# A two-layer retention tower with eight experts: feed-forward groups interleaved on TensorE, one tile fewer, and expert weights split early and kept in DRAM as two parts

## The chip, the cores and the metric

The kernel runs on one core of a Trainium2 chip. The metric is the device time of one execution in microseconds (us). TensorE is called PE, VectorE DVE, ScalarE ACT, GpSimd POOL, SyncE SP.

## The reference, cut to what matters

The input is cut into 128 sequences of 46 patches (5888 tokens of 256 features). Two retention layers follow, then one layer in which each token goes to the best two of eight experts, weighted by its probabilities.

```python
h = tok(x, W, b, gamma, beta)                      # [128, 46, 256], layer-normed
for i in range(2):                                 # retention layer on layernorm(h)
    xn = layer_norm(x); q, k, v = xpos(xn @ Wq), xpos(xn @ Wk), xn @ Wv
    y = group_norm((q @ k.T * decay) @ v)
    x = silu(xn @ Wg) * y @ Wo + x
    x = gelu(layer_norm(x) @ ffn_w1) @ ffn_w2 + x  # 256 -> 1024 -> 256
h = h + x
xf = layernorm(layernorm(h)); topk_p, topk_i = top_k(softmax(xf @ router_w.T), 2)
for eid in range(8):
    gate, up = split((xf * dense_gate[:, eid:eid + 1]) @ gate_up_w[eid].T)   # 256 -> 2 x 512
    out = out + (silu(gate) * up) @ down_w[eid].T                            # 512 -> 256
return h + out
```

## The kernel before, in words

Everything is written by hand for each engine, in the order in which it runs; semaphores tie the engines together, and an engine that waits holds up all that stands behind it.

**The two layers.** The tokens go in 16 blocks of 368 (8 sequences). There are 32 items (2 layers x 16 blocks), and a software pipeline runs iterations -1 to 34 (`ITERATIONS`, `LAST` = 34, `ITEMS` = 32). `STAGES` says how many iterations behind its item a stage runs: embed, load and turn one ahead, attend at 0, mix 1, feed 2, finish and route 3, place and scatter 4 behind. So an iteration holds pieces of up to five items, and PE takes them in the order of `group_order` (q, k, embed, yT, xn2T, v, g, wo, the first hidden chunks, scores, y, more hidden chunks, the two first groups of `ffn2`, the transposes xnT, the last group of `ffn2`). PSUM is a ring of 8 banks: `BANKS` gives each group its bank, and a group starts when its bank has been emptied (`start`, `left`).

**Precision.** The products of attention, feed-forward and the experts' gate and up take each operand as a rounded part (hi) and the rest (lo), three passes in `product_of_halves`. ACT makes hi by a copy, DVE or POOL make lo by a subtraction. The weights of the layers come in 512 KB pieces and are split so, the first six at the start (`early_piece`, `early_hi_part`, `early_lo_part`), the others later (`load_pieces` at iterations 13, 16 and 18, `split_weights`).

**One iteration on the side engines.** ACT evicts q and k (`leave`, line 949); SP sends them through a DMA that swaps neighbouring partitions (line 547); POOL multiplies by the cosine (1663), DVE the swapped copy by the sine (`sine_product`, 1307) and only then evicts the embedding (`add`, 1202), normalises it (1337, 1341), and adds wo (1202). SP's last store of an iteration is x_mid, which waits for the eviction of the last `ffn2` group.

**Routing.** From iteration 19 on, `finish` adds the embedding hb (fetched from DRAM) and normalises (`finish`, DVE 1291), `route` computes the eight probabilities, `place` gives each token a slot among its experts' rows, and POOL scatters the rows to DRAM.

**The experts.** The rows lie in 100 tiles of 128 (`TILES`, rounded up to an even number). For each tile: load the rows, scale, transpose (`turn_in`), gate and up (`gate_up`, 842, 12 matmuls of 512 columns), ACT's silu (`swish`), DVE's product (`hidden`), transpose, down (`down`, 862), ACT's eviction (`back`), and POOL's scattered add to the output (`add_tile`). The experts' weights (1 MB gate and up, 512 KB down each) are loaded raw from iteration 32 on (`load_expert`, 595), split by ACT (1061) and DVE (1469) in `split_experts`, and PE waits for the split in `gate_up`. Tile 0 and 1 begin behind the last iteration.

The lines that set the order on SP and ACT at the start and the end of an iteration:

```python
if it.has("feed") and it.layer("feed") == 0:
    left(w, ("ffn2", 2))
    apart()
    store(sp, xr_d, it.block("feed"), x_mid[it.parity("feed")], x_out_stored.sem)
...
if it.has("attend"):
    for n in range(4):
        leave(("qk"[n // 2], n % 2), qk[:, n])
```

Of the kernel before, what the change touches and what calls it, by code (L numbers as in the profile page):

```python
# [7 lines left out]
ALU = mybir.AluOpType  # L8
# [21 lines left out]
TILES += TILES % 2  # L30
SPARE = TILES - TOP * TOKENS // P
EARLY = 14
# [20 lines left out]
DN = EC * D  # L53
RAW = 1024
# [84 lines left out]
def group_order():  # L139
# [17 lines left out]
    for c in range(DC):  # L157
        yield "route", ("xfT", c)
    yield "feed", ("ffn1", 1)
# [11 lines left out]
    for c in range(DC):  # L171
# [5 lines left out]
BANKS = {"q": (1, 3), "k": (0, 2), "embed": (4, 5, 6), "yT": (1, 3), "xn2T": (0, 2), "v": (4, 7), "g": (5, 6), "wo": (7, 4, 2), "xfT": (1, 3),  # L177
         "logits": (0,), "scores": (4, 5, 6, 7), "y": (0, 2), "ffn1": (0, 2, 1, 3, 4, 5, 6, 7), "ffn2": (1, 3, 6), "xnT": (4, 5), "prefix": (7,)}


def plan_ring():

    where, uses, plan = {}, [0] * 8, {}
    for _, key in group_order():
        where[key] = BANKS[key[0]][key[1]]
    for n in ITERATIONS:
        for stage, key in group_order():
            if Iteration(n).has(stage) and (n, key[0]) != (LAST, "prefix"):
                plan[n, key] = (where[key], uses[where[key]])
                uses[where[key]] += 1  # L190
    return where, plan


def build(nc, x_d, w_tok_d, w_att_d, w_f1_d, w_f2_d, w_rt_d, w_gu_d, w_dn_d, fm_d, tm_d, rope_d, decay_d, sq_d, small_d, out_d):
    rows_d = nc.dram_tensor("expert_rows", [SLOTS, ROW], F32).ap()
    h_d = nc.dram_tensor("embedded", [TOKENS, D], F32).ap()
    xr_d = nc.dram_tensor("between_layers", [TOKENS, D], F32).ap()

    with ExitStack() as ctx:
# [31 lines left out]
        resid_xf = sb("resid_xf", [P, 3 * D + 6 * ROW])  # L231
        resid = resid_xf[:, 0:3 * D].rearrange("p (j d) -> p j d", d=D)
        xf_both = resid_xf[:, 3 * D:].rearrange("p (k j d) -> p k j d", k=2, d=ROW)
# [63 lines left out]
        xfT = buf("xfT", [P, DC, 3 * P])  # L297
        hb = buf("hb", [P, 3, D])
# [22 lines left out]
        e_hid = two_later("e_hid", [P, EFF])  # L321
        e_hidT = two_later("e_hidT", [P, EC, P])
# [12 lines left out]
        past = sb("past", [P, SAFE * EXPERTS], where=later)  # L335
        tile_e = sb("tile_e", [P, SAFE], where=later)
        tile_c = sb("tile_c", [P, SAFE], where=later)
        tile_f = sb("tile_f", [P, 2, SAFE], where=later)

# [60 lines left out]
        raw_gu_in = [sem(f"raw_gu_in{e}") for e in range(EXPERTS)]  # L400
        gu_hi, gu_split = sem("gu_hi"), sem("gu_split")
        last_counted, last_placed = sem("last_counted"), sem("last_placed")
        dn_in = [sem(f"dn_in{e}") for e in range(EXPERTS)]
        dn_ready = sem("dn_ready")
# [61 lines left out]

        def rows_of(dram, blk):
# [14 lines left out]
        def _(sp):  # L482
# [20 lines left out]
            def iteration(it):  # L503
                w = Waits(sp, it)
                for q, late in ((6, -3), (8, 0), (10, 2)):
                    if it.n == BLOCKS + late:
                        load_pieces(q)
# [15 lines left out]
                if it.n == LAST:  # L523

                    full(w, ("ffn1", 7), back=1)
                    apart()
                    load_expert(4)
# [3 lines left out]
                    load_tile(1, 1)  # L531
                    full(w, ("ffn2", 2), back=1)
                    apart()
                    load_expert(5)
                    load_expert(6)
                if it.has("attend"):
                    for a, name in enumerate("qk"):
# [38 lines left out]
                if it.n == ITEMS:  # L576

                    left(w, ("wo", 2))
                    apart()
                    left(w, ("yT", 1))  # L580
                    apart()
                    w.at(gated, DC)
                    apart()
                    for e in range(3):
                        load_expert(e)
                if it.n == ITEMS + 1:
                    w.at(lo_ready["xn2T"], DC)
                    apart()
                    load_expert(3)
                if it.n == LAST:  # L590
                    full(w, ("logits", 0))
                    apart()
                    load_expert(7)
# [25 lines left out]
            with sp.Fori(SAFE // 2 - 1, TILES // 2 - 1) as i:  # L619
                load_two(i)  # L620

            for u in range(2):
                sp.wait_ge(e_added[u].sem, 16 * (TILES // 2))
# [3 lines left out]
        def _(pe):  # L627
            pe.wait_ge(cleared, CLEARED)
            pe.wait_ge(first_in, 16 * 2)

            def iteration(it):
# [8 lines left out]
                if it.n == -1:  # L640
                    pe.wait_ge(consts_in, 16 * 8)
                if it.n == 1:
                    pe.wait_ge(w_o_in, 16)
                order = (key for stage, key in group_order() if it.has(stage) and (it.n, key[0]) != (LAST, "prefix"))
# [59 lines left out]
                def ffn2(j):  # L704
                    m = ROWS[j]
                    bk, done = start(("ffn2", j))
                    product_of_halves(bk[0:m, 0:D], [([w_f2[:, k, f] for k in range(2)], [hid[:, k, f, j * P:j * P + m] for k in range(2)])
                                                     for f in range(FC)], None if j else "hid", swapped=True).then_inc(done, 1)
# [36 lines left out]
                if it.n == LAST:  # L745
                    turn_in(0, 0)
                if it.has("route"):
                    w.next(xf_ready)
                    for c in range(DC):
                        turn(("xfT", c), xf[it.parity("route")], tiles)  # L750
                if it.has("feed"):
                    ffn1(1)
                if it.has("route"):
                    left(w, ("xfT", DC - 1))
# [1082 lines left out]
```

## Time and profile before

| | |
|---|---|
| median of 3 runs | 1924.2 us (1921.7 to 1926.67) |
| the profiled execution | 1924.16 us |
| its span, first to last instruction | 1922.3 us |
| PE busy | 1786.9 us, 93% |
| DVE, ACT, POOL busy | 1181.4, 886.5, 947.6 us |
| DMA | 131.58 MB, mean 68 GB/s |
| PE: hidden chunks and ffn2 (line 670) | 308.1 and 294.2 us |
| PE: gate and up (line 842), down (line 862) | 318.5 and 189.5 us |

The profile is one execution. Its page gives the busy time of each engine, a strip of 40 equal slices, and groups of instructions with what ended the idle time ahead of them. PE is nearly always busy, so the page says where it is not; the reasons are read in the timeline, in which each line has its start, its duration, and in brackets how long its engine stood idle and for whom. A matmul group's duration is modelled and overlaps its neighbours a little.

### The profile page before, as it was taken

The numbers are of one execution on the slowest core, as the hardware profiler recorded it, in microseconds if no ns is written. First come the engines' busy times: TensorE is split into PE (matmuls) and PEld (weight loads), VectorE is DVE, ScalarE is ACT, GpSimd is POOL, SyncE is SP. The second block draws the span as 40 slices with busy tenths as digits, with TensorE's granted clock in tenths as the row PEclk, the third lists the DMA queues.
The fourth block names the chain that finished last, engine by engine and source line by source line (L and its number), as shares of the span: only waits on it lengthen the run. The fifth ranks groups of instructions, "written<-read, shape, count | busy, mean of one in ns | idle before, by whom it ended". The sixth has DMA issues, their size and how long they took to land.

```text
span 1922.3 us, 50028 instructions
## 1 busy us (share of the span) xinstructions
PE 1786.9 (93%) x18280; PEld 1633.0 (85%) x18281; DVE 1181.4 (61%) x3318; ACT 886.5 (46%) x1853; POOL 947.6 (49%) x1001
## 2 busy tenths in 40 slices
PE   4799999999999998999999999987699999999996
PEld 3689989999999998999999888987588888888885
DVE  5865666656766556677677666766664455445442
ACT  2354545554555554666665655655422222222221
POOL 3534444344543454477776777763553333333332
PEclk8799999999999999999999999997799999999998
DMA  5112111112120111121221212214633333333332
GB/s 195 65 41 72 64 56 50 49 64 72 57 71 33 50 69 63 41 69 61 81 69 65 70 57 81 73 50 151 214 81 56 53 53 50 50 53 52 50 51 33
DMA packets 85571, 131.58 MB, mean 68 GB/s; under 512 B 10640, under 2 KB 67472, under 8 KB 84368
## 3 DMA queue, kind: packets, MB, share of 16 engines
q1 hardware_dynamic: 64736, 98.71, 15.6%
q0 software_dynamic: 19392, 26.69, 8.0%
q10 hardware_dynamic: 1264, 3.67, 0.5%
q8 instruction: 128, 2.10, 0.4%
q14 instruction: 51, 0.42, 0.1%
HBM read 58.93 MB, written 45.98 MB: 55 GB/s over the span
## 4 chain that ended last, share of the span: by engine, by line
PE 64%; ACT 12%; DVE 11%; issue 5%; DMA 4%; POOL 2%; SPq 1%; POOLq 0%; DVEq 0%; ACTq 0%
PE ps L670 26%; PE ps L842 14%; PE ps L862 9%; PE ps L655 7%; DVE hb L1341 2%; PE ps L788 2%; ACT hid_whole L949 2%; PE ps L849 2%; ACT hid L954 2%; PE ps L769 2%; ACT xn L988 2%; DVE stat_embed L1149 2%; PE ps L678 1%; PE ps L828 1%; DVE hb L1337 1%
## 5 line engine op out<-in xcount | busy, mean ns | idle before, releaser
L842 PE MATMUL ps<-w_e,e_inT 128*128 x1200 | 318.5, 415 | 9.8 <-DVE w_e L1469 6.6
L670 PE MATMUL ps<-xn2T,w_f 128*128 128x368 f32 x1536 | 308.1, 351 | 12.9 <-ACT xn2T_whole L949 4.7
L670 PE MATMUL ps<-w_f,hid 128*128 128x256 f32 (+1 forms) x2304 | 294.2, 283 | 11.3 <-ACT hid L954 11.2
L670 PEld LDWEIGHTS ps<-w_f,hid 128*128 128x128 f32 (+1 forms) x2304 | 279.7, 184 | 18.8 <-ACT hid L954 18.6
L670 PEld LDWEIGHTS ps<-xn2T,w_f 128*128 128x128 f32 x1536 | 268.2, 196 | 26.7 <-DVE x_mid L1202 7.3
L842 PEld LDWEIGHTS ps<-w_e,e_inT 128*128 128x128 f32 x1200 | 228.2, 190 | 61.4 <-issue 10.3
L670 PE MATMUL ps<-xnT,w_att 128*128 128x368 f32 x1152 | 222.6, 348 | 7.4 <-DVE w_f L1184 4.4
L1189 DVE TENSOR_TENSOR hid<-hid_whole,hid 128x368 fp32r<-128x368 f32 x256 | 140.7, 550 | 140.0 <-ACT hid_whole L949 139.9
L670 PEld LDWEIGHTS ps<-xnT,w_att 128*128 128x128 f32 x1152 | 206.2, 196 | 10.6 <-DVE w_f L1184 4.6
L1553 DVE SCALAR_TENSOR_TENSOR e_hid<-ps,e_gate,e_act 128x512 f32<-128x512 f32 x100 | 75.1, 751 | 225.7 <-PE ps L842 225.4
L1742 POOL DMA_INDIRECT out<-e_out,index x100 | 157.3, 1573 | 113.4 <-ACT e_out L1076 71.9
L954 ACT ACTIVATE hid<-ps 128x368 fp32r<-128x368 f32 x256 | 122.9, 480 | 191.0 <-PE ps L670 187.8
L1656 POOL TENSOR_TENSOR xnT<-xnT_whole,xnT 128x368 fp32r<-128x368 f32 x64 | 56.9, 909 | 287.0 <-ACT xnT_whole L949 287.0
L862 PE MATMUL ps<-w_e,e_hidT 128*128 x800 | 189.5, 380 | 2.3 <-DVE running L1456 1.4
L862 PEld LDWEIGHTS ps<-w_e,e_hidT 128*128 128x128 f32 x800 | 144.2, 190 | 18.5 <-issue 3.1
L1663 POOL TENSOR_TENSOR qkr<-qk,rope 128x368 f32<-128x368 f32 x128 | 119.8, 962 | 71.1 <-ACT qk L949 71.1
L1307 DVE TENSOR_TENSOR swapped_qk<-swapped_qk,rope 128x736 f32<-128x736 f32 x64 | 65.8, 1033 | 137.6 <-DMA swapped_qk<-qk 137.6
L1738 POOL COPY index<-token_of 128x1 int32 (+1 forms) x100 | 24.5, 245 | 220.8 <-DMA out<-e_out,index 200.4
L1688 POOL TENSOR_TENSOR qkr<-qkr,swapped_qk 128x368 f32<-128x368 f32 x128 | 122.2, 984 | 2.2 <-DVE swapped_qk L1307 2.2
L949 ACT ACTIVATE hid_whole<-ps 128x368 f32<-128x368 f32 x256 | 123.2, 481 | 0.0
L949 ACT ACTIVATE qk<-ps 128x368 f32<-128x368 f32 x128 | 57.9, 476 | 132.1 <-PE ps L670 131.8
L1718 POOL DMA_INDIRECT expert_rows<-resid_xf,pos_i x96 | 101.1, 1053 | 29.8 <-issue 27.1
(200 smaller groups left out, 3184.5 us busy)
## 6 DMA issues: line engine op xcount, KB each, us to landing
swapped_qk<-qk SPq DMA_DIRECT2D x128, 184.0 KB, 2.2
e_in<-expert_rows SPq DMA_DIRECT2D x100, 132.5 KB, 2.1
patches<-in_x SPq DMA_DIRECT2D x16, 736.0 KB, 4.2
w_e<-in_w_gu SPq DMA_DIRECT2D x8, 1024.0 KB, 7.3
embedded<-hb SPq DMA_DIRECT2D x16, 256.0 KB, 2.2
between_layers<-x_mid SPq DMA_DIRECT2D x16, 256.0 KB, 2.2
x_in<-between_layers SPq DMA_DIRECT2D x16, 256.0 KB, 2.7
hb<-embedded SPq DMA_DIRECT2D x16, 256.0 KB
```

The source lines that it names most:

```text
L655: last = pe.matmul(out, a, b, start=n == 0, stop=n == len(pairs) - 1)
L670: last = pe.matmul(out, a, b, start=k == c == 0, stop=k == 2 and c == n - 1)
L842: last = pe.matmul(ps[:, 1 + 2 * n + u, :], e_inT[u][:, x, c], w_e[:, bass.ds(e, 1), at:at + EFF].rearrange("p a n -> p (a n)"), start=k = ...
L862: last = pe.matmul(ps[:, 7, 0:D], e_hidT[u][:, f], w_e_raw[:, bass.ds(e, 1), at:at + D].rearrange("p a n -> p (a n)"), start=f == 0, stop= ...
L949: act.activation(out, bk[0:rows, 0:cols], func, **kw).then_inc(free, 1)
L954: act.activation(out, by_seq(bk[:, 0:BLOCK]) if key[0] == "xnT" else bk[:, 0:BLOCK], func, **kw).then_inc(hi_ready["hid" if key[0] == "ffn ...
L1189: dve.tensor_tensor(hid[:, 1, f], hid_whole[:, f % 3], hid[:, 0, f].bitcast(F32), ALU.subtract).then_inc(lo_ready["hid"].sem, 1)
L1553: dve.scalar_tensor_tensor(e_hid[u][:], ps[:, 3 + u, :], e_gate[u][:], e_act[u][:], ALU.mult, ALU.mult).then_inc(e_hid_ready[u].sem, 1)
L1663: signal("attend", pool.tensor_tensor(qkr[:, n].rearrange("p (q t) -> p q t", t=SEQ), qk[:, n].rearrange("p (q t) -> p q t", t=SEQ), cosin ...
L1688: pool.tensor_tensor(qkr[:, n], qkr[:, n], swapped_qk[:, n], ALU.add).then_inc(rotated.sem, 1)
L1718: pool.indirect_dma_start(rows_d, bass.IndirectOffsetOnAxis(pos_i[0:m, n:n + 1], 0), xf[it.parity("scatter")][0:m, j], None).then_inc(scat ...
L1742: pool.indirect_dma_start(out_d, bass.IndirectOffsetOnAxis(index[u][:], 0), e_out[u][:], None, compute_op=ALU.add).then_inc(e_added[u].sem ...
```

## The change

- `ffn2` takes the groups 0 and 1 together: first the hi passes of chunks 0 to 6 of both, then of each the hi pass of chunk 7 and the other two parts. Group 2 follows alone.
- `BANKS`: wo moves from banks 7, 4, 2 to 1, 3, 2; xfT from 1, 3 to 4, 7; the last iteration's xfT has a key of its own (6, 7).
- `TILES` is 99, no longer rounded up; the expert loops end with a single tile. `EARLY` is 13 instead of 14.
- Gate and up weights (8 MB) are cut in 11 slices of 1536 columns (the last 1024). Slice k is loaded at the end of iteration k+1, copied by ACT to hi and reduced by DVE to lo in iteration k+2, and both parts are stored in DRAM (`gate_up_hi`, `gate_up_lo`). `load_expert` fetches hi, lo and down (2.5 MB); `split_experts` is gone, and POOL passes the landing on to PE (`weights_ready`).
- The experts' loads are issued earlier in iterations 32 to 34; tiles 0 and 1 are loaded and transposed in iteration 33 and their gate and up products stand in the middle of iteration 34.
- The start: PE waits for w_tok and the patches only; ACT loads and rounds the first two pieces before it waits for these; centring and `prepare` come before the embedding's eviction on DVE; POOL makes lo of pieces 0 and 1, DVE of pieces 2 to 5, in iterations 0 and 1.
- hb and xfT move to space that lasts; `hidden` writes over e_act, and the table's scratch tiles lie in other buffers.

```diff
-TILES += TILES % 2
-EARLY = 14
+EARLY = 13
+SLICE = 1536
+SLICES = -(-EXPERTS * GU // SLICE)
...
-BANKS = {... "wo": (7, 4, 2), "xfT": (1, 3), ...
+BANKS = {... "wo": (1, 3, 2), "xfT": (4, 7), "last_xfT": (6, 7), ...
...
+        def slice_of(k):
+            here = slice(k * SLICE, min((k + 1) * SLICE, EXPERTS * GU))
+            many = here.stop - here.start
+            return here, resid_xf[:, SLICE:SLICE + many], resid_xf[:, 0:many]
...
@@ sync, iteration
+                if it.n == ITEMS:
+                    for half in range(2):
+                        left(w, ("y", half), back=1)
+                        apart()
+                    for e in range(3):
+                        load_expert(e)
+                if it.n == ITEMS + 1:
+                    left(w, ("wo", 2), back=1)
...
+                    load_expert(3)
+                    sp.wait_ge(tab_ready, 1)
+                    sp.wait_ge(scattered.sem, 96 * EARLY)
+                    load_tile(0, 0)
+                    load_tile(1, 1)
+                    full(w, ("ffn1", 7))
+                    apart()
+                    load_expert(4)
                 if it.n == LAST:
                     full(w, ("ffn2", 2), back=1)
                     apart()
                     load_expert(5)
                     load_expert(6)
+                    w.at(stats["finish1"], 1)
+                    apart()
+                    load_expert(7)
...
+                if it.n - 2 in range(SLICES):
+                    store_slice(it.n - 2)
...
+                if it.n - 1 in range(SLICES):
+                    load_slice(it.n - 1)
+
+            def load_slice(k):
+                here, _, raw_here = slice_of(k)
...
+                    sp.wait_ge(slice_out, 32 * k)
+                sp.dma_start(raw_here, w_gu_d.rearrange("p e c n -> p (e c n)")[:, here]).then_inc(slice_in, 16)
+
+            def store_slice(k):
+                here, hi, lo = slice_of(k)
+                sp.wait_ge(slice_lo, k + 1)
+                sp.dma_start(gu_d[0][:, here], hi).then_inc(slice_out, 16)
+                sp.dma_start(gu_d[1][:, here], lo).then_inc(slice_out, 16)
 
             def load_expert(e):
-                sp.dma_start(w_e_raw[:, e, GU:2 * GU], w_gu_d[:, e].rearrange("p c n -> p (c n)")).then_inc(raw_gu_in[e], 16)
-                sp.dma_start(w_e_raw[:, e, 2 * GU:2 * GU + DN], w_dn_d[:, e].rearrange("p c n -> p (c n)")).then_inc(dn_in[e], 16)
+                for part in range(2):
+                    sp.dma_start(w_e_raw[:, e, part * GU:(part + 1) * GU], gu_d[part][:, e * GU:(e + 1) * GU]).then_inc(e_w_in[e], 16)
+                sp.dma_start(w_e_raw[:, e, 2 * GU:2 * GU + DN], w_dn_d[:, e].rearrange("p c n -> p (c n)")).then_inc(e_w_in[e], 16)
...
@@ tensor
-            pe.wait_ge(cleared, CLEARED)
-            pe.wait_ge(first_in, 16 * 2)
+            pe.wait_ge(cleared, 8)
+            pe.wait_ge(first_in, 16)
...
+                def ffn2(js):
+                    banks = [start(("ffn2", j)) for j in js]
+                    for (out, _), j in zip(banks, js):
+                        for f in range(FC - 1):
+                            if j == 0:
+                                w.at(hi_ready["hid"], f + 1)
+                            ffn2_pass(out, j, f, 0)
+                    for (out, done), j in zip(banks, js):
+                        if j == 0:
+                            w.at(hi_ready["hid"], FC)
+                        ffn2_pass(out, j, FC - 1, 0)
+                        for k in (1, 2):
+                            for f in range(FC):
+                                if j == 0 and k == 2:
+                                    w.at(lo_ready["hid"], f + 1)
+                                last = ffn2_pass(out, j, f, k)
+                        last.then_inc(done, 1)
...
                 if it.n == LAST:
-                    turn_in(0, 0)
+                    pe.wait_ge(tab_ready, 1)
+                    pe.wait_ge(e_lo_ready[0].sem, 1)
+                    turn_in(1, 0)
+                    gate_up(0, 0, 0)
+                    gate_up(1, 1, 0)
...
-                pe.wait_ge(gu_split, e + 1)
+                pe.wait_ge(e_w_ready, e + 1)
...
@@ scalar, iteration
+                if it.n - 2 in range(SLICES):
+                    slice_hi_part(it.n - 2)
                 if it.has("attend"):
                     for n in range(4):
                         leave(("qk"[n // 2], n % 2), qk[:, n])
...
+            def slice_hi_part(k):
+                _, hi, raw_here = slice_of(k)
+                act.wait_ge(slice_in, 16 * (k + 1))
+                act.activation(hi.bitcast(F32R), raw_here, ACT.Copy).then_inc(slice_hi, 1)
...
@@ vector, iteration
+                if it.n - 2 in range(SLICES):
+                    slice_lo_part(it.n - 2)
                 sine_product(0)
+                if it.n == 1:
+                    for q in range(4, 6):
+                        early_lo_part(q)
...
+            def slice_lo_part(k):
+                _, hi, raw_here = slice_of(k)
+                dve.wait_ge(slice_hi, k + 1)
+                dve.tensor_tensor(raw_here.bitcast(F32R), raw_here, hi, ALU.subtract).then_inc(slice_lo, 1)
...
@@ gpsimd, iteration
+            def weights_ready(first, end):
+                for e in range(first, end):
+                    pool.wait_ge(e_w_in[e], 48)
+                    pool.sem_inc(e_w_ready, 1)
```

The order of instructions on SP from the end of one first-layer iteration (the stores of x_mid) into the next, before:

```order
L474 DMA between_layers<-x_mid 128x2x256
L474 DMA between_layers<-x_mid 112x256
L547 DMA swapped_qk<-qk 64x736 x4
L555 DMA patches<-in_x 128x1472
L474 DMA embedded<-hb 128x2x256
```

and in the changed kernel (resid_xf is the slice's room):

```order
L483 DMA between_layers<-x_mid 128x2x256
L483 DMA between_layers<-x_mid 112x256
L618 DMA resid_xf<-in_w_gu 128x1536
L576 DMA swapped_qk<-qk 64x736 x4
L624 DMA gate_up_hi<-resid_xf 128x1536
L625 DMA gate_up_lo<-resid_xf 128x1536
L586 DMA patches<-in_x 128x1472
```

The slice's load now stands between the stores of x_mid and the swaps; its two stores stand between the swaps and the next patches.

On ACT, around the border of two iterations in the first layer (the last eviction is xnT, the next ones are q and k), before:

```order
L954 ACTIVATE xnT<-ps,fm 128x8x46 x2
L949 ACTIVATE xnT_whole<-ps,fm 128x368 x2
L949 ACTIVATE qk<-ps 128x368 x4
L981 ACTIVATE gates_yT<-ps,fm 128x4x46 x4
L954 ACTIVATE xn2T<-ps,fm 128x368
```

and in the changed kernel:

```order
L1017 ACTIVATE xnT<-ps,fm 128x8x46 x2
L1012 ACTIVATE xnT_whole<-ps,fm 128x368 x2
L1125 ACTIVATE resid_xf<-resid_xf 128x1536
L1012 ACTIVATE qk<-ps 128x368 x4
L1044 ACTIVATE gates_yT<-ps,fm 128x4x46 x4
```

The copy of the slice stands ahead of the four evictions. On DVE the subtraction stands in the same way ahead of the two sine products.

## Rows read from the trace of the kernel before

**Rows 1.** The page, granted clock of PE in 40 equal slices, in tenths of full speed

```profile
PEclk8799999999999999999999999997799999999998
```

**Rows 2.** Timeline of one first-layer iteration, 385 to 412: start us, duration us, engine, line, [idle before <- releaser]

```profile
386.98 4.37 PE L670 MATMUL ps<-xnT,w_att 128*128 128x368 f32 x24
...
389.49 3.48 POOL L1663 TENSOR_TENSOR qkr<-qk,rope 128x368 f32<-128x368 f32 x4 [1.85 <-ACT qk L949]
...
391.39 0.48 ACT L949 ACTIVATE qk<-ps 128x368 f32<-128x368 f32 x1 [0.58 <-PE ps L670]
...
394.81 0.93 DVE L1307 TENSOR_TENSOR swapped_qk<-swapped_qk,rope 128x736 f32<-128x736 f32 x1 [1.05 <-DMA swapped_qk<-qk]
...
397.81 3.11 PE L670 MATMUL ps<-w_att,xnT 128*128 128x256 f32 x24
...
405.57 1.05 DVE L1202 TENSOR_TENSOR x_mid<-ps,x_in 128x256 f32<-128x256 f32 x3
...
406.68 0.97 PEld L670 LDWEIGHTS ps<-xn2T,w_f 128*128 128x128 f32 x6 [0.38 <-DVE x_mid L1202]
```

**Rows 3.** Timeline of the iteration that starts at 547.04

```profile
547.04 4.37 PE L670 MATMUL ps<-xnT,w_att 128*128 128x368 f32 x24
...
548.69 0.90 SPq L494 DMA_DIRECT2D resid_xf<-in_w_att  x2
...
555.45 1.76 DVE L1307 TENSOR_TENSOR swapped_qk<-swapped_qk,rope 128x736 f32<-128x736 f32 x2 [7.78 <-DMA swapped_qk<-qk]
...
567.87 1.27 PE L670 MATMUL ps<-xn2T,w_f 128*128 128x368 f32 x6 [0.83 <-DVE x_mid L1202]
```

**Rows 4.** Tile resid_xf, 540 to 600: its two loads, issue to landing

```profile
DMA to landing us min/median/max: 4.0/4.6/5.2
```

**Rows 5.** Timeline of a second-layer iteration, 856 to 900: products of POOL and DVE

```profile
863.98 2.23 POOL L1663 TENSOR_TENSOR qkr<-qk,rope 128x368 f32<-128x368 f32 x2
...
866.20 1.73 DVE L1307 TENSOR_TENSOR swapped_qk<-swapped_qk,rope 128x736 f32<-128x736 f32 x1
```

**Rows 6.** The page, group of the ffn2 matmuls: busy us, mean ns | idle before, releaser

```profile
L670 PE MATMUL ps<-w_f,hid 128*128 128x256 f32 (+1 forms) x2304 | 294.2, 283 | 11.3 <-ACT hid L954 11.2
```

**Rows 7.** Waits of PE, 700 to 1290: total us, times, longest

```profile
PE ps L655 <- ACT v L949: 7.6, 12, 1.5
```

**Rows 8.** Timeline of the start, 0 to 36

```profile
9.94 8.22 PE L655 MATMUL ps<-w_tok,patches 128*128 128x256 f32 x24 [9.94 <-DMA ln_rows<-in_tm]
...
20.10 0.65 DVE L1165 TENSOR_REDUCE v_mean<-resid_xf 128x16 f32<-128x512 f32 x1
...
21.72 3.25 DVE L1337 SCALAR_TENSOR_TENSOR hb<-hb,mv_embed,tm 128x256 f32<-128x256 f32 x3
...
30.73 2.29 DVE L1174 SCALAR_TENSOR_TENSOR lowered_embed<-mv_embed,rstd_embed 128x3 f32<-128x3 f32 x1 [1.76 <-POOL rstd_embed L1648]
...
34.75 1.49 PE L678 MATMUL ps<-ident,xn 128*128 128x128 f32 x6 [16.60 <-ACT xn L988]
```

**Rows 9.** Timeline between the last iterations and the experts, 1290 to 1412

```profile
1325.38 1.91 ACT L1061 ACTIVATE w_e<-w_e 128x2048 fp32r<-128x2048 f32 x1 [3.44 <-DMA w_e<-in_w_gu]
...
1327.72 0.96 DVE L1291 TENSOR_TENSOR hb<-hb,x_mid 128x768 f32<-128x768 f32 x1 [3.98 <-DMA hb<-embedded]
...
1358.50 0.18 PE L818 MATMUL ps<-either,sq_r 128*128 128x32 f32 x1
...
1385.88 5.46 PE L842 MATMUL ps<-w_e,e_inT 128*128 x12 [6.62 <-DVE w_e L1469]
...
1392.69 3.05 PE L842 MATMUL ps<-w_e,e_inT 128*128 x12 [0.71 <-ACT e_inT L1065]
```

**Rows 10.** Windows: stretch, its us, busy us of PE, PEld, DVE, ACT, POOL, PEclk, DMA share, GB/s

```profile
1320.00:1325.00 5.00, 3.75 (x33) 3.53 (x31) 3.53 (x9) 1.92 (x1) 0.47 (x1) 1.00 1.02 407
```

**Rows 11.** Timeline of the last tiles, 1880 to 1923: gate-up groups

```profile
1892.12 3.14 PE L842 MATMUL ps<-w_e,e_inT 128*128 x12
...
1897.30 3.16 PE L842 MATMUL ps<-w_e,e_inT 128*128 x12
```

More of the change, by code:

```diff
@@ L158, in group_order @@
         yield "route", ("xfT", c)
+    for c in range(DC):
+        yield "route", ("last_xfT", c)
     yield "feed", ("ffn1", 1)
@@ L187, in plan_ring @@
         for stage, key in group_order():
-            if Iteration(n).has(stage) and (n, key[0]) != (LAST, "prefix"):
+            if Iteration(n).has(stage) and key[0] not in other_keys(n):
                 plan[n, key] = (where[key], uses[where[key]])
@@ L320, in build @@
         e_act = two_later("e_act", [P, EFF])
-        e_hid = two_later("e_hid", [P, EFF])
-        e_hidT = two_later("e_hidT", [P, EC, P])
+        e_hidT_both = sb("e_hidT", [P, 2, EC, P], where=later)
+        e_hidT = [e_hidT_both[:, u] for u in range(2)]
         e_out = two_later("e_out", [P, D])
@@ L639, in iteration @@
                         pe.wait_ge(weights_split, pieces - 2)
-                if it.n == -1:
-                    pe.wait_ge(consts_in, 16 * 8)
                 if it.n == 1:
                     pe.wait_ge(w_o_in, 16)
-                order = (key for stage, key in group_order() if it.has(stage) and (it.n, key[0]) != (LAST, "prefix"))
+                order = (key for stage, key in group_order() if it.has(stage) and key[0] not in other_keys(it.n))
                 def start(key):
@@ L702, in ffn1, with ffn2_pass @@
                                                        for c in range(DC)], None if f else "xn2T").then_inc(done, 1)
-                def ffn2(j):
+                def ffn2_pass(out, j, f, k):
+                    x, z = [(0, 0), (1, 0), (0, 1)][k]
                     m = ROWS[j]
-                    bk, done = start(("ffn2", j))
-                    product_of_halves(bk[0:m, 0:D], [([w_f2[:, k, f] for k in range(2)], [hid[:, k, f, j * P:j * P + m] for k in range(2)])
-                                                     for f in range(FC)], None if j else "hid", swapped=True).then_inc(done, 1)
+                    return pe.matmul(out[0:m, 0:D], hid[:, z, f, j * P:j * P + m], w_f2[:, x, f], start=k == f == 0, stop=k == 2 and f == FC - 1)
+                def ffn2(js):
[15 more added lines that the diff above has]
+                        last.then_inc(done, 1)
                 if it.has("attend"):
@@ L848, in turn_hidden @@
                 for f in range(EC):
[L849 removed]
+                    last = pe.transpose(ps[:, 5 + u, f * P:(f + 1) * P], e_act[u][:, f * P:(f + 1) * P], ident[:])
                 last.then_inc(e_hid_turned[u].sem, 1)
@@ L1024, in iteration @@
                     for c in range(DC):
-                        leave(("xfT", c), xfT[:, c, 0:BLOCK], ACT.Identity, scale=fm[:, 6, 0, c:c + 1], bias=fm[:, 6, 1, c:c + 1])
+                        leave(("xfT", c) if it.n < LAST else ("last_xfT", c), xfT[:, c, 0:BLOCK], ACT.Identity, scale=fm[:, 6, 0, c:c + 1], bias=fm[:, 6, 1, c:c + 1])
+                if it.n == LAST:
+                    swish(1, 0)
                 gelu(1)
```

284 lines of the change are left out of this document (131 added, 153 removed).

## The prediction

> **What bounds the kernel now.** I read the page's 40 slices first: the granted clock of TensorE (PE) is 9 nearly everywhere and falls to 7 in two neighbouring slices behind the middle, and at the very start [rows 1]. Those are the places where PE is starved; everywhere else it is the bound, and only what puts a hole into PE's order, or removes one, counts. Then I took one first-layer iteration in order of time [rows 2]. E below is the moment at which PE ends the last feed-forward group and starts q and k: 386.98. Four iterations on it is 547.04 [rows 3], so each takes 40.0 us, and in the stretch shown no hole of PE is longer than 0.4 us. But one chain beside PE has no slack: ScalarE (ACT) evicts k by E+4.9; the swapped halves come back by DMA; VectorE (DVE) ends its second sine product at E+8.8, then evicts the embedding, normalises, and adds wo, until E+19.6. The next group of PE waits for exactly that add (0.38 us on PE's load side) [rows 2].
>
> How little slack that is, the trace shows by an accident. One iteration later in the run (E = 547.04) two 512 KB weight loads are issued at E+1.65, ahead of the swaps in SP's queue. The second sine product ends at E+10.2 instead of E+8.8, 1.4 us late, and PE goes on at E+20.83 instead of E+19.64, 1.2 us late [rows 3]. So this chain is paid out by PE at 1 for 1, less 0.25 us.
>
> **The slices (first layer, iterations 2 to 12).** Added for each: a 768 KB load, an ACT copy of 128x1536 ahead of the q and k evictions, a DVE subtraction of 128x1536 ahead of the sine products, two 768 KB stores. SP issues the load behind the x_mid store of the iteration before, which waits for the last feed-forward group; that is the place of the two loads above, E+1.65, and ACT needs it first thing. Step by step:
> - Landing: of those two loads of 512 KB, one landed 4.0 and one 5.2 us after its issue [rows 4], so 512 KB are there at E+5.65 and 1 MB at E+7.3. 768 KB lie between: E+6.3. The Trainium skill (DMA: Bandwidth & Descriptors, Anatomy of one DMA) fits a DMA by 2.0 us plus bytes over 436 GB/s; by that the slice would be there at E+5.45, and the sum below would be 8 us smaller.
> - ACT: 128x2048 took 1.91 us [rows 9], so 1536 take about 1.45; then four evictions of 0.44. The last ends at E+9.5 instead of E+4.9: 4.6 late.
> - DVE against POOL: POOL's four products of q and k with the cosine took 0.87 each while DVE was idle [rows 2]. After the change they fall together with the slice's subtraction and the sines. Where such a pair met, DVE's sine took 1.73 instead of 0.93 [rows 5]. Between 0 and 1.6 us over both sines; I take 0.8.
> - PE: 4.6 + 0.8 - 0.25 = 5.15. PE first stands before v (it comes at E+10.8 for a bank that now is free at about E+14.6), then before the wo add. A hole of 6.6 us was followed by a half-speed gate-up group (5.46 us against 3.05) [rows 9]; one of 0.83 us by none [rows 3]. For a hole of 3 to 4 us: 0 to 1 us more, I take 0.15.
> So 5.3 us in each of iterations 3 to 11. The last slice has 1024 columns (512 KB: 0.65 earlier, copy 0.5 shorter): 4.2. The first costs nothing, since the iteration before it has no feed-forward stage and its load goes out early. Subtraction and stores lie in idle DVE and DMA time. **9 x 5.3 + 4.2 = +52 us.** Ends: 3.7 each (landing as 512 KB, no meeting with POOL) gives +36, 7.0 each (landing as 1 MB, all meetings, slow clock) gives +67.
>
> **Feed-forward groups side by side.** Before, PE did 7 passes of hidden chunks and stood 0.35 us for ACT's last chunk: 11.2 us over the whole run [rows 6], one such hole an iteration. Now 14 passes stand ahead of it, 0.85 us more work than the hole. A few holes are for chunk 6 and stay. **-10 us** (7 to 11.2); DVE's adds of the first group come a little later, covered.
>
> **Banks.** wo no longer waits for v's eviction: 7.6 us in 12 holes of the second layer [rows 7], but POOL's gated product ends only about 0.25 us sooner than that. 0.25 x 15 = **-3.5 us** (0 to 7.6). xfT takes over banks that are free by then.
>
> **The start.** PE began at 9.94, behind the last constants; now it needs w_tok and the patches. They land some 2 us sooner, for two weight pieces now share the DMA engines with them: -2. From the embedding's end at 18.16 to the first transpose at 34.75 runs a DVE/POOL/ACT chain [rows 8]. Out of it go the centring of a weight piece (from 20.10 to 21.7, 1.6 us) and POOL's weight subtractions beside it. DVE's three products at 21.72 took 3.25 us beside the one and its lowering 2.29 beside the next; at the rate of DVE's sine, 736 columns in 0.93 [rows 2], the three of 256 take some 1.3, and the small one under 0.3. 1.6 + 1.95 + 2.0 = -5.5. The subtractions for pieces 2 to 5 move to DVE into gaps of iterations 0 and 1. **-7.5 us** (5 to 9).
>
> **Between the layers' end and the experts.** Before, x_mid's partner hb came 3.98 us late, behind 4.5 MB of expert weights; DVE's finish began at 1327.72, the iteration ended at 1358.50, and tile 2's gate-up, from which on nothing stops, began at 1392.69 [rows 9]. After: hb lands early, finish begins 4.7 us sooner (the 3.98 of waiting, and a split that delayed x_mid's last add), and some of the slow clock goes (1.5). That puts the end U of the iteration at 1352.3. Tiles 0 and 1 are then done inside the last iteration. But tile 2's rows are issued behind experts 5, 6 and 7, which cannot start before U: 7.9 MB, and 1.2 MB of scattered rows and results, at 385 GB/s (five us of such loads moved 407 [rows 10]; I take 5% less) are 23.5 us; with landing, transpose and eviction gate-up starts at U+27.5 = 1379.8, at half speed (2.7 us more). 1392.7 - 1379.8 - 2.7 = **-10 us** (5 to 16). Late next: rows of tile 2, not weights. What the removed splits took of ACT and DVE was inside this wait.
>
> **One tile fewer.** Gate-up to gate-up is 5.18 us [rows 11]: **-5.2 us**. The last three scattered adds follow as before.
>
> Sum: +52 - 10 - 3.5 - 7.5 - 10 - 5.2 = +15.8 on the profiled execution's 1924.16 us (span 1922.3); the median of the runs is 1924.2, the same. **1940 us.** No change means within 0.3%, 5.8 us.
>
> **Rivals.**
> 1. *The slice copy is covered* (the other side). If the load came by E+1.5, ACT would copy before q is full, nothing shifts, and the savings stand alone: 1924 - 36, and 10 to 17 for what is still late = 1898 to 1905. It decides by where the load is issued: the order of SP's instructions speaks against it for ten of eleven slices. It would also come out if I overrate the 1 for 1. 0.13.
> 2. *Small lateness*: 3.7 us a slice, +36 against -36: 1924. For it speaks the 4.0 us landing [rows 4]. 0.20.
> 3. *Every meeting and the clock*: 7 us a slice: 1956. PE's hole before v nears 4.5 us. For it: every sine that met POOL was longer [rows 5]. The Trainium skill (SBUF — State Buffer, Who interferes with whom) has the two engines lock each other out for a whole instruction; by that rule the full 1.6 us are due, and this rival holds. 0.20.
> 4. *Nothing gained at the experts*: the loads are 21 MB instead of 12.6, tile rows queue behind them and POOL waits for expert 7 before its last power. If tile 2 starts where it did: 1950. 0.12.
> The forecast keeps 0.35.
>
> **The numbers.** Range 1918 to 1962: from a bit under rival 2 to above rival 3, leaving out rival 1 and the far ends. Faster by over 0.3%: 0.11 of rival 1, 0.02 of rival 2 = 0.13. Within 0.3%: 0.02 + 0.13 + 0.02 (forecast) = 0.17. Slower: 0.05 of rival 2, all of 3 and 4, 0.33 of the forecast = 0.70.
>
> **What would show it.** In iterations 3 to 12: ACT's 128x1536 copy with some 4 us of idle before it, released by the slice's DMA; PE idle about 4 us before v, released by DVE's eviction of the embedding, and 1 us before the wo add; a period of 45 us against 40.0 in iterations 13 to 15. No hole of 0.35 us ahead of the second-layer feed-forward groups. First transpose near 27 us. Tile 2's rows landing with expert 7. If the period of iterations 3 to 12 is under 42 us, the forecast is wrong.

## The result and the profile after

The changed kernel takes 1931.5 us (median of 10 runs, 1927.8 to 1933.0) beside 1924.0 for the kernel before in the same comparison: ratio 1.0038, 95% interval 1.0024 to 1.0051. That is 7.5 us slower; forecast was 1940.0, 15.8 slower. The profiled execution has a span of 1929.1 us against 1922.3. From here on "before" and "after" are the two kernels, "hole" is a time in which PE stands, and E+6.3 is 6.3 us behind the start E of q and k. The page of after, PE's granted clock in 40 slices (answers to [rows 1]; the dip is still there, one slice later):

```profile
PEclk8799999999999999999999999999789999999998
```

**The slices.** Timeline of a first-layer iteration of after, E = 365.48 (answers to [rows 2]):

```profile
365.48 4.37 PE L703 MATMUL ps<-xnT,w_att 128*128 128x368 f32 x24
...
367.12 0.45 SPq L618 DMA_DIRECT2D resid_xf<-in_w_gu  x1
...
371.83 1.48 ACT L1125 ACTIVATE resid_xf<-resid_xf 128x1536 fp32r<-128x1536 f32 x1 [7.00 <-DMA resid_xf<-in_w_gu]
373.22 1.56 ACT L1012 ACTIVATE qk<-ps 128x368 f32<-128x368 f32 x4
373.42 1.76 DVE L1534 TENSOR_TENSOR resid_xf<-resid_xf 128x1536 fp32r<-128x1536 f32 x1 [7.32 <-ACT resid_xf L1125]
...
376.99 3.00 DVE L1367 TENSOR_TENSOR swapped_qk<-swapped_qk,rope 128x736 f32<-128x736 f32 x2 [1.81 <-DMA swapped_qk<-qk]
...
379.91 1.07 DVE L1257 TENSOR_TENSOR hb<-ps,tm 128x256 f32<-128x256 f32 x3
380.37 5.49 PE L703 MATMUL ps<-w_att,xnT 128*128 128x256 f32 x24 [3.84 <-DVE hb L1257]
```

The load is issued at E+1.64, its copy starts at E+6.35, k is evicted by E+9.3 and the second sine product ends at E+14.5 instead of E+8.8. PE stands 3.84 us before v, for DVE's eviction of the embedding. No wait stands before the wo add. The same iteration in windows (stretch, its length, busy PE, PEld, DVE, ACT, POOL, PEclk, DMA share, GB/s): behind the hole PE runs 5.5 us at a granted clock of 0.50, so v takes 5.49 instead of 3.11 [rows 2].

```profile
376.50:380.37 3.87, 0.04 (x1) 0.00 (x0) 3.38 (x4) 2.89 (x6) 2.70 (x3) 0.91 0.95 377
380.37:385.90 5.53, 5.53 (x25) 5.53 (x26) 5.28 (x13) 0.60 (x2) 3.19 (x5) 0.50 0.70 225
385.90:392.00 6.10, 6.10 (x31) 5.47 (x31) 4.90 (x14) 1.63 (x4) 5.92 (x6) 0.95 0.20 63
```

**The second layer.** Waits of PE in ten of its iterations (total us, times, longest), first of before, then of after. The ten iterations last 393.9 and 382.1 us. The transposes that before keeps in xfT lie in resid_xf in after, so the wait of 3.7 us for them is in both:

```profile
PE ps L655 <- ACT v L949: 6.7, 10, 1.5
PE ps L670 <- ACT hid L954: 4.7, 14, 0.4
PE ps L655 <- ACT xfT L949: 3.7, 10, 0.4
```

```profile
PE ps L688 <- ACT resid_xf L1012: 3.7, 10, 0.4
PE ps L741 <- ACT hid L1017: 1.7, 5, 0.4
```

Gone are the whole wait for v's eviction (6.7 us) and 3.0 us of the hole before the feed-forward output.

**The start and the transition.** Timeline of after (answers to [rows 8, 9]):

```profile
9.06 8.07 PE L688 MATMUL ps<-w_tok,patches 128*128 128x256 f32 x24 [9.06 <-DMA patches<-in_x]
...
19.20 1.30 DVE L1404 SCALAR_TENSOR_TENSOR hb<-hb,mv_embed,tm 128x256 f32<-128x256 f32 x3
...
25.40 0.16 DVE L1229 SCALAR_TENSOR_TENSOR lowered_embed<-mv_embed,rstd_embed 128x3 f32<-128x3 f32 x1 [1.98 <-POOL rstd_embed L1711]
...
27.50 1.46 PE L711 MATMUL ps<-ident,xn 128*128 128x128 f32 x6 [10.37 <-ACT xn L1051]
...
1344.87 0.85 PE L711 MATMUL ps<-ident,xn 128*128 128x128 f32 x6
...
1345.39 0.96 DVE L1346 TENSOR_TENSOR hb<-hb,x_mid 128x768 f32<-128x768 f32 x1
...
1375.59 0.18 PE L883 MATMUL ps<-either,sq_r 128*128 128x32 f32 x1
...
1393.40 11.88 SPq L635 DMA_DIRECT2D e_in<-expert_rows  x3
...
1404.25 0.66 PE L893 MATMUL ps<-ident,e_x 128*128 128x128 f32 x2 [12.83 <-DVE e_x L1614]
1405.57 5.28 PE L907 MATMUL ps<-w_e,e_inT 128*128 x12 [0.67 <-ACT e_inT L1129]
...
1412.88 3.11 PE L907 MATMUL ps<-w_e,e_inT 128*128 x12
```

Tile 2's rows are issued at 1393.40, behind the last three experts and the store of the last residual. The loads of rows from 1375 to 1420 landed after these times; 9.8 is the longest, 2.1 the usual one:

```profile
DMA to landing us min/median/max: 2.0/2.1/9.8
```

**The ledger.** The table gives the time from E to E in the profiled executions of all kernels below. E3, E13, E16, E31 are the starts of q and k in iterations 3, 13, 16 and 31. A span between two of them is the difference of two rows like the first above. Each row is one execution, and the comparisons ran on different chips (the kernel before took 1924.0, 1919.2, 1923.5, 1924.4 and 1920.7 us beside them), so the runs are compared by their ratios. E3 alone differs by 3 us between before and "in place", which differ only in the experts.

```
                        E3    E3 to E13   E16 to E31
before                142.9     404.1       587.1
after                 133.6     456.2       570.2
change, again         133.2     455.1       571.7
change, down's wait   133.7     458.3       570.9
rows first            131.8     454.8       571.8
both mends            132.1     402.9       568.0
load early            133.0     400.0       571.8
no slices             133.3     400.3       568.5
subtraction late      135.4     470.2       568.8
change, old banks     132.4     455.0       586.7
change, old groups    134.0     462.5       584.0
before, banks         141.8     405.7       583.4
before, groups        139.2     401.1       591.0
before, both          139.3     402.2       569.8
before, banks, order  142.0     406.7       575.5
before, in place      139.9     405.3       588.6
```

### The profile page after: what moved, and what is told of

The parts are those of the page before. It is cut to its first block, busy times and chain, and to the rows that moved or that the text cites. A ratio compares the mean times of both kernels' runs of the same rounds, so it can differ in the third digit from the quotient of the medians.

```text
span 1929.1 us, 49803 instructions
## 1 busy us (share of the span) xinstructions
PE 1788.3 (93%) x18254; PEld 1645.1 (85%) x18255; DVE 1203.2 (62%) x3317; ACT 887.3 (46%) x1853; POOL 957.6 (50%) x996
## 4 chain that ended last, share of the span: by engine, by line
PE 74%; DVE 7%; DMA 6%; ACT 5%; issue 3%; POOL 2%; SPq 1%; POOLq 0%; DVEq 0%; ACTq 0%
PE ps L703 23%; PE ps L907 14%; PE ps L741 13%; PE ps L926 9%; PE ps L688 6%; PE ps L848 3%; DMA resid_xf<-in_w_gu 2%; PE ps L914 2%; PE ps L829 2%; DMA swapped_qk<-qk 2%; PE ps L711 2%; DVE swapped_qk L1367 1%; PE ps L893 1%; DVE hb L1408 1%; ACT resid_xf L1012 1%
## 5 line engine op out<-in xcount | busy, mean ns | idle before, releaser
L907 PE MATMUL ps<-w_e,e_inT 128*128 x1188 | 311.1, 411 | 3.7 <-DVE e_inT L1628 2.1
L741 PE MATMUL ps<-w_f,hid 128*128 128x256 f32 (+1 forms) x2304 | 286.2, 282 | 1.7 <-ACT hid L1017 1.7
L1244 DVE TENSOR_TENSOR hid<-hid_whole,hid 128x368 fp32r<-128x368 f32 x256 | 146.3, 572 | 138.7 <-ACT hid_whole L1012 138.3
L1619 DVE SCALAR_TENSOR_TENSOR e_act<-ps,e_gate,e_act 128x512 f32<-128x512 f32 x99 | 74.3, 751 | 216.7 <-PE ps L907 216.4
L1726 POOL TENSOR_TENSOR qkr<-qk,rope 128x368 f32<-128x368 f32 x128 | 141.4, 1129 | 127.1 <-ACT qk L1012 127.0
L703 PE MATMUL ps<-w_att,xnT 128*128 128x256 f32 x768 | 117.3, 317 | 38.2 <-DVE hb L1257 38.2
L703 PEld LDWEIGHTS ps<-w_att,xnT 128*128 128x128 f32 x768 | 110.8, 221 | 40.6 <-DVE hb L1257 40.4
L1367 DVE TENSOR_TENSOR swapped_qk<-swapped_qk,rope 128x736 f32<-128x736 f32 x64 | 79.9, 1260 | 74.6 <-DMA swapped_qk<-qk 74.5
## 6 DMA issues: line engine op xcount, KB each, us to landing
e_in<-expert_rows SPq DMA_DIRECT2D x99, 132.5 KB, 2.1
```

Of the source, the lines that this page charges most:

```text
L703: last = pe.matmul(out, a, b, start=k == c == 0, stop=k == 2 and c == n - 1)
L741: return pe.matmul(out[0:m, 0:D], hid[:, z, f, j * P:j * P + m], w_f2[:, x, f], start=k == f == 0, stop=k == 2 and f == FC - 1)
L907: last = pe.matmul(ps[:, 1 + 2 * n + u, :], e_inT[u][:, x, c], w_e[:, bass.ds(e, 1), at:at + EFF].rearrange("p a n -> p (a n)"), start=k = ...
L1244: dve.tensor_tensor(hid[:, 1, f], hid_whole[:, f % 3], hid[:, 0, f].bitcast(F32), ALU.subtract).then_inc(lo_ready["hid"].sem, 1)
L1367: dve.tensor_tensor(both, both, sine, ALU.mult).then_inc(sinned_ready.sem, 1)
L1726: signal("attend", pool.tensor_tensor(qkr[:, n].rearrange("p (q t) -> p q t", t=SEQ), qk[:, n].rearrange("p (q t) -> p q t", t=SEQ), cosin ...
```

## The experiments

**Load early** (`e1_load_early`) and **no slices** (`e2_no_slices`). The edit shown is that of the first. The second leaves out the loads, copies, subtractions and stores of the slices, and the experts load the raw weights into both parts, so its output is not the reference's; the bytes of the experts' loads are the same.

```diff
+                if it.n - 1 in range(SLICES):
+                    load_slice(it.n - 1)
                 if it.has("feed") and it.layer("feed") == 0:
                     left(w, ("ffn2", 2))
                     apart()
                     store(sp, xr_d, it.block("feed"), x_mid[it.parity("feed")], x_out_stored.sem)
...
-                if it.n - 1 in range(SLICES):
-                    load_slice(it.n - 1)
```

> The slice's load goes out one step earlier in SP's order: behind the store of the embedding (about 20 us after E) instead of behind the store of x_mid (1.65 us after the next E). Nothing else changes. Theory 1 (the order of SP alone makes the slices dear: the load is late for the copy, the copy delays the evictions of q and k, and PE pays that 1 for 1): copy and subtraction fall into idle time of ACT and DVE, the period of iterations 3 to 11 goes from 45.2 to about 40, and 1931.5 falls by 45 to 55, to 1877 to 1886. Rival A (ACT's and DVE's work itself and its meetings with POOL make up a good part, wherever the load stands): at least 1.5 us of each slice stays, period 41.5 or more, time 1893 to 1905. Rival B (the growth of the first layer has another cause than the slices): 1925 or more.

> Leaves out the split of the gate and up weights altogether (no slice loads, copies, subtractions, stores); the experts load the raw weights into both parts, in the same bytes. It gives the whole price of the slices. Between the two traces the first layer's iterations 3 to 12 grew by 52.1 us, and the side-by-side groups should have taken some 3.5 off there, so theory 1 puts the price at 55.6 and the time at 1876. The sum of the prediction had 52: 1879.5. Rival (the slices cost 3.7 each as in the prediction's second rival, and the rest of the growth is clock and DMA from elsewhere): 1931.5 - 36 = 1895.

With the load early: 1874.7 us, ratio 0.9763 (0.9746 to 0.9781). Without the slices: 1873.5, ratio 0.9761 (0.9741 to 0.9780). Beside the change's 1.0038 that is 53 us each. The table has 56 in iterations 3 to 12. So the slices cost what was forecast, and practically all of it is the place of one load in SP's queue: with the load early everything else of the slices stays, and costs nothing that the runs or the table (400.0 and 400.3) show. Timeline of the early load, E = 335.73:

```profile
334.95 1.50 ACT L1125 ACTIVATE resid_xf<-resid_xf 128x1536 fp32r<-128x1536 f32 x1
...
336.55 1.76 DVE L1534 TENSOR_TENSOR resid_xf<-resid_xf 128x1536 fp32r<-128x1536 f32 x1 [0.20 <-ACT resid_xf L1125]
337.68 0.84 ACT L1012 ACTIVATE qk<-ps 128x368 f32<-128x368 f32 x2 [1.23 <-PE ps L703]
```

The copy starts before E and is over before q is full. The subtraction ends as POOL's first product begins (338.31 and 338.24). Theory 1 holds.

**Subtraction late** (`e3_lo_late`): `slice_lo_part` stands behind `sine_product(1)` instead of ahead of `sine_product(0)`.

> The change, with DVE's subtraction of the slice moved behind the second sine product. Theory 1 (in its old place it is hidden: DVE stands another 1.8 us for the swapped halves behind it; the lateness is all of the load and ACT's copy): the move puts its 1.76 us into the chain ahead of the eviction of the embedding, for which PE's v waits: 1.5 to 1.8 more in each of ten iterations, 1931 + 15 to 18 = 1946 to 1949. Rival (the prediction's 0.8 us for DVE against POOL is caused by it): 1923 to 1928.

1945.8 us, ratio 1.0112 (1.0097 to 1.0128), 13 to 14 more than the change, a little under theory 1's 15 to 18. The table has 14.0 in ten iterations. In its old place the subtraction is hidden (DVE stands 1.81 us behind it). The rival falls: this subtraction does not make the lateness.

**Undoing the banks** (`e4_old_banks`) **and the side-by-side groups** (`e5_old_ffn2`) in the change.

```diff
-BANKS = {..., "wo": (1, 3, 2), "xfT": (4, 7), ...}
+BANKS = {..., "wo": (7, 4, 2), "xfT": (1, 3), ...}
```

```diff
-                    ffn2((0, 1))
+                    for j in range(2):
+                        ffn2((j,))
```

> The change with the old banks for wo (7, 4, 2) and xfT (1, 3) alone. Theory 1 (the wait for v's eviction, 6.7 us in ten second-layer iterations of the trace before, is gone whole and nothing took its place; also the stretch of gates of POOL 5.3 us there): the time rises by 9 to 14 us, to 1941 to 1945. Rival (as the prediction had it, POOL's gated product ends only 0.25 us sooner, so that undoing gives 3.5 and the rest of the second layer's gain has another cause): 1935.

> The change with the feed-forward output groups one after the other again. Theory 1 (the prediction's step: one hole of 0.30 to 0.35 us in each of 32 iterations): +10, to 1941.5. Rival (in the trace after, 5 of 10 second-layer iterations still have a hole there, 1.7 us in all against 4.7): +7 or less, to 1938.

Old banks: 1948.2, ratio 1.0153 (1.0136 to 1.0170). Old groups: 1951.0, ratio 1.0157 (1.0137 to 1.0177). Each is 1.15 to 1.2% above the change, some 22 us; in the one profiled execution of each it is 14.8 and 22.7 (on another chip than the change's, on which the kernel before ran 4.8 us faster). By the runs both theories were too small for both. So the edits were made on the kernel before as well.

**The two on the kernel before, apart and together** (`b1_banks`, `b2_ffn2`, `b3_both`; the edits above turned round), with the change again (`after_again`).

> The change itself, word for word, as the measure for the runs beside it on the same chip: ratio to the kernel before 1.0038 again.

> The kernel before with the new banks for wo and xfT alone (its groups one after the other). Theory 1 (the two savings overlap: with the old group order POOL's gated product is the next wait, as in the run with the old group order, whose second layer's fifteen periods are only 3.2 us shorter than those of before): 3 to 5 us less than before. Rival (the banks alone are worth what undoing them cost, some 15 to 22): 15 or more less.

> The kernel before with the feed-forward output groups side by side alone (its banks old). Theory 1 (first-layer periods fall by 0.6, in the second layer the saved hole comes back as a longer wait of wo for v's eviction, which stands on ACT behind the finish's normalisation, which waits for DVE: 1.4 us each instead of 0.7): 7 to 9 less than before, of it nothing in the second layer. Rival (the saving holds in both layers, as the prediction's 10 or as undoing it cost, 22): 10 to 22 less, second-layer period 38.5 or less.

> The kernel before with both the new banks and the side-by-side groups, and nothing else of the change. Apart they gave 6.0 and 3.8 us (ratios 0.9969 and 0.9980). Theory 1 (each one's saving is handed over to the other's wait, so that both together give far more than the sum): the second layer's fifteen periods fall from 587 to some 571 as in the change, the first layer's by 0.6 each: 22 to 26 us less than before, ratio 0.987 to 0.989. Rival (they add up, and what undoing one in the change cost had to do with the slices): 10 us less, 0.995.

The change again: 1930.9, ratio 1.0043 (1.0028 to 1.0058). Banks alone: 0.9969 (0.9952 to 0.9985), 6 us. Groups alone: 0.9980 (0.9969 to 0.9992), 4 us, under both of its theories (7 to 9 and 10 to 22). Both: 1899.9, ratio 0.9878 (0.9862 to 0.9895), 20 to 27 us, 23.5 in the middle, as its theory 1 said. Together they give more than twice the sum of the two alone. In the second layer's fifteen iterations both give 17.3 us, the banks alone 3.7, and the groups alone make it 3.9 longer. Waits in ten second-layer iterations with the groups alone, then with both:

```profile
PE ps L655 <- ACT v L967: 14.4, 10, 1.5
...
ACT resid_xf L1006 <- DVE sunk L1335: 8.5, 10, 0.9
...
PE ps L708 <- ACT hid L972: 1.7, 6, 0.3
```

```profile
ACT resid_xf L1006 <- DVE sunk L1335: 8.5, 10, 0.9
...
PE ps L708 <- ACT hid L972: 1.4, 4, 0.3
```

Side by side, the first output group ends later. DVE's adds and its `sunk` (a factor of the normalisation) come later, and ACT's normalisation of the finished rows waits for them (8.5 us in ten; 1.8 in before). v's evictions stand behind that normalisation. With the old banks wo waits for them: 14.4 us where before had 6.7. With the new banks that wait is gone, although ACT still waits its 8.5 us.

**The order of two products** (`b4_product_first`), on the kernel before with the new banks.

```diff
+                if it.has("finish") and it.has("mix"):
+                    w.at(gated, 2)
                 sine_product(1)
```

> The kernel before with the new banks alone, and one wait more: in the second layer DVE's second sine product waits for POOL's gated product, so that the two never run together and POOL goes first (with the side-by-side groups DVE is late enough for this by itself: the product takes 0.97 us there, 1.27 here). Theory 1 (this order is part of what the two edits give only together): the product takes 0.97, PE's load side no longer waits for it (3.7 us in ten iterations), these ten take 387 to 388 instead of 391.2, the whole run 3 to 6 us less than with the banks alone. Rival (the order is a by-product; what the two give together is the hole ahead of the feed-forward groups alone): the ten take 391 as before, no change in the time.

1909.2 us, ratio 0.9943 (0.9925 to 0.9961), 5 us under the banks alone though only a wait was added. The two intervals overlap a little: taken together, the difference is 0.4 to 10 us. The traces bear it out: the ten iterations take 385.6 instead of 391.2. The product as a group of instructions (busy us, mean ns), first with the banks alone, then with the wait:

```profile
L1681 POOL TENSOR_TENSOR gates_yT<-gates_yT 128x368 f32<-128x368 f32 x20 | 25.0, 1270 | 0.0
```

```profile
L1683 POOL TENSOR_TENSOR gates_yT<-gates_yT 128x368 f32<-128x368 f32 x20 | 19.1, 976 | 0.0
```

Waits in the same ten iterations, banks alone, then with the wait:

```profile
PE ps L670 <- ACT hid L954: 5.5, 16, 0.4
...
PEld ps L655 <- POOL gates_yT L1681: 3.7, 8, 0.8
```

```profile
DVE swapped_qk L1307 <- POOL gates_yT L1683: 18.0, 10, 1.9
...
PE ps L670 <- ACT hid L954: 5.0, 15, 0.4
```

The product is shorter and the wait of PE's load side (PEld) for it is gone. So the order in which the two run is part of what the edits give together. In the change the late DVE brings it about by itself: 20 products take 19.8 us there, 25.8 in before. "Both" has its ten in 378.9, another 6.7 less; 3.6 of that is the hole before the feed-forward output (5.0 to 1.4), the other 3.1 stay open.

**The rows of tiles 2 and 3 first** (`e6_rows_first`), **and with the early load** (`e7_early_rows`).

```diff
                     full(w, ("ffn2", 2), back=1)
                     apart()
+                    load_two(0)
                     load_expert(5)
...
-            with sp.Fori(0, SAFE // 2 - 1) as i:
+            with sp.Fori(1, SAFE // 2 - 1) as i:
```

> The change, with the loads of the rows of tiles 2 and 3 issued ahead of the loads of experts 5, 6 and 7 in the last iteration (in the trace after they are issued at 1393.40 behind the store of the last residual, and take 9.8 us to land, beside the three experts, against 2.1 for such a load otherwise). Theory 1 (tile 2's gate-up waits for its rows alone): it starts right behind the last logits, 10 to 12 us sooner, at full clock: 9 to 13 us less than after. Rival (POOL, which stands until expert 7 has landed before its last power and first adds, takes over the wait at tile 2's or 3's result): 3 to 6 less.

> The change with both mends: the slice's load one step earlier, and the rows of tiles 2 and 3 ahead of experts 5 to 7. Theory 1 (they lie in different stretches and add up: 55 and 8): 1931 - 52 - 7.5 = 1871, ratio to before 0.972 to 0.974. Rival (with the layers done sooner or in another phase the transition has another last wait, so that the second mend gives nothing): 1875 to 1879, 0.976.

Rows first: 1923.6, ratio 1.0010 (0.9994 to 1.0027), 5 to 7 us under the change's two ratios. Timeline:

```profile
1374.10 0.18 PE L884 MATMUL ps<-either,sq_r 128*128 128x32 f32 x1
...
1391.43 0.66 PE L894 MATMUL ps<-ident,e_x 128*128 128x128 f32 x2 [2.21 <-DVE e_x L1615]
1392.76 5.48 PE L908 MATMUL ps<-w_e,e_inT 128*128 x12 [0.67 <-ACT e_inT L1130]
...
1410.17 2.11 PE L908 MATMUL ps<-w_e,e_inT 128*128 x8 [1.65 <-DVE e_inT L1629]
```

Tile 2 starts 18.7 us behind the iteration's end instead of 30.0, still at half speed. The next pair's rows then come late (PE waits 1.65 us in the last line), and of the 11.3 us some 4 are given back. Neither theory had the size: it lies between them. With both mends: 1866.4 us (1864.3 to 1874.8), ratio 0.9713 (0.9692 to 0.9734), 63 us under the change by the ratios and 3% under the kernel before. The two mends add up (53 and 5 to 7), as theory 1 said.

**Two small ones** on the tile's time of 5.176 us instead of 5.203: the wait put back into the down product (`e8_wait_in_down`), and on the kernel before `e_act` in place of `e_hid` (`b5_in_place`).

> The change with one wait of PE put back into each tile's down product (for the expert's weights, whose number is in a register, as before; it is always met). In the trace after, tiles follow each other every 5.176 us, in that of before every 5.203. Theory 1 (the dropped wait is that difference): +2.6 us, 1933.5. Rival (the difference comes from elsewhere, as the tile's in-place product): no change.

> The kernel before, with the hidden values of a tile written over the activated ones instead of into a tile of their own, as the change has it. Theory 1 (this makes a tile 0.027 us shorter: gate-up 3.12 instead of 3.14 to 3.16): tiles follow each other every 5.176 us instead of 5.203, 2.6 us less over the run. Rival (it comes from something else): 5.203, no change.

Ratio 1.0036 (1.0022 to 1.0050) and 1.0000 (0.9987 to 1.0014). These intervals are too wide to tell 2.6 us, but the traces can: from tile 3 on, the tiles follow each other every 5.178 us with the wait and every 5.204 in place. Neither is the cause; it stays open.

## Why the prediction was off, step by step

**The slices, +52: right in size.** Measured 53 in the runs, 56 in the table. Landing (forecast E+6.3; the copy starts at E+6.35), k's eviction (E+9.5; E+9.3) and the start of v (E+14.6; E+14.9) were as forecast. Beside its sum the prediction quotes a fit of the Trainium skill (DMA: Bandwidth & Descriptors, Anatomy of one DMA), which the page gives for the path through GpSimd. By it 768 KB take 3.8 us; these loads went by SP's queue and took 4.7 in the median. Inside the sum two errors cancelled, so that part of the good size is luck. The forecast had 1 us before the wo add and 0.15 for the clock. In truth the hole before v was 4.07 a piece and none stood before the wo add, but PE's work took 1.66 more a piece, nearly all of it v at the low clock (4.55 to 5.49 instead of 3.11): PE was busy 165.2 us in four iterations of after and 158.6 in four of before. The wait of PE in these four, and PE's busy time in windows, after and before:

```profile
PE ps L703 <- DVE hb L1257: 16.3, 4, 4.4
```

```profile
320.00:501.60 181.60, 165.24 (x1971) 156.40 (x1970) 113.98 (x280) 87.30 (x180) 75.86 (x85) 0.95 0.30 103
```

```profile
306.50:467.20 160.70, 158.59 (x1972) 149.63 (x1971) 105.12 (x276) 81.72 (x176) 69.57 (x85) 1.00 0.17 58
```

The 0.83 us hole without slow clock [rows 3] was no guide for one of 4.

**Side by side -10, banks -3.5: the step that failed.** Together they gave 23.5 us, not 13.5, and alone 4 and 6, not 10 and 3.5. That is the whole miss, within the noise: the rest was forecast at +29.3 (52 - 7.5 - 10 - 5.2), and the change stands 31 above "both" (1.0038 over 0.9878, of 1924). Two sentences of the step did not hold. "POOL's gated product ends only about 0.25 us sooner than that" took the product's length as given. It was long because it met DVE's sine, and the other edit moved that meeting. The Trainium skill (SBUF — State Buffer, Who interferes with whom) calls the ports that GpSimd and VectorE share an exclusive lock, with the order of issue deciding who blocks. The traces agree: the sum of the two stays at 2.3 us, and its split changes. With both edits the product took 0.97 and the sine 1.35 us on the mean, with the banks alone 1.27 and 1.04. And "DVE's adds of the first group come a little later, covered" is only so with the new banks. With the old ones that lateness eats the second layer's saving: PE's wait for v's eviction goes from 6.7 to 14.4 us in ten iterations. Each edit was priced against the cover that the other takes away.

**The start, -7.5: right.** The first transpose came at 27.50 (forecast 27). E0 was 7.3 us sooner in the trace, 6.5 against "both". The three products fell from 3.25 to 1.30 us and the small one from 2.29 to 0.16 (forecast 1.3 and under 0.3). PE itself began only 0.9 sooner, not 2; the chain behind the embedding made up for it (6.2 shorter, not 5.5).

**The transition, -10: it gave 6.9.** From the start of iteration 33 to tile 3 before took 75.0 us, after 68.1: -6.9. finish began 0.5 us behind that start instead of 4.8, as forecast. The iteration gave 4.9 us of the forecast 6.2. The rows of tile 2 did queue behind the experts. But they were also issued only behind the residual's store, and tile 2 came at U+30.0, not U+27.5.

**The tile, -5.2: right, with 2.7 beside it.** From tile 3 to the last product: 502.3 against 510.2. Besides the tile, each of the 95 steps is 0.027 us shorter, cause unknown; the forecast had no term for it.

**The rivals.** The second (1924) and third (1956) were both about the price of a slice. It was 5.3 to 5.6, between them. The first named the right switch, the place where the load is issued, but that place was the late one. The fourth fell, for tile 2 did gain; its queue of rows behind the experts was there.

## What to carry to other kernels

Do not add up savings on one chain taken one at a time. Ask of each whether the next wait behind it is one that another edit removes, and whether its duration comes from a meeting that another edit moves; then price the pair. A prefetch belongs in the queue where its buffer comes free, not where the old code had room: one line moved here is worth 53 us of 1931. When small loads and bulk loads share a queue, issue the small one that somebody waits for first.

## What was not expected of the hardware

- An added wait made the kernel some 5 us faster (0.4 to 10): with DVE held until POOL's product was done, 20 products took 19.1 instead of 25.0 us, and the sines came later where nobody waited for them.
- A hole of 3.84 us before v was followed by 5.5 us at a granted clock of 0.50. On the mean of four iterations 4.07 us of hole cost 5.7.
- A load of 132.5 KB issued behind three experts took 9.8 us to land, where 2.1 is usual.
